# Rebuilding the opening of a three-layer graph-attention kernel

### What does this kernel compute?

```python
mask = adjacency_matrix.astype(jnp.float32) + jnp.eye(n, dtype=jnp.float32) > 0
x = node_features
for l in range(attn_w.shape[0]):
    si = x @ attn_w[l, :d]
    sj = x @ attn_w[l, d:]
    scores = si[:, :, None] + sj[:, None, :] + attn_b[l]
    scores = jnp.where(scores >= 0, scores, 0.2 * scores)
    scores = jnp.where(mask, scores, -jnp.inf)
    attn = jax.nn.softmax(scores, axis=-1)
    agg = jnp.einsum('bij,bjd->bid', attn, x)
    h = layernorm(x + agg, g1[l], beta1[l])
    ff = jax.nn.gelu(h @ W1[l] + b1[l], approximate=False) @ W2[l] + b2[l]
    x = layernorm(h + ff, g2[l], beta2[l])
return x
...
x = _layernorm(x + _L0_gnn_ref(x, adj, ...), axis=-1)
```

### What was edited?

In the slot in which `v` is unit 0, TensorE's list is replaced by `opening`: the spreading of unit 1's s_j moves ahead of the four aggregations, and 6 and 40 transposes of the identity, written to a PSUM bank that holds nothing yet, are put in. 36 more follow the spreading of unit 0's s_j one slot earlier. VectorE makes unit 1's scores and shifts ahead of unit 0's reciprocals and first residual, not between its two residuals. GpSimd waits for unit 0's complete h before it splits unit 1's x, and it splits W2 after that, not ahead of unit 0's reciprocal deviations.

```diff
@@ gpsimd, slot
-                if v and v.is_first():
-                    weight_lo(1)
                 if v:
                     rstd_of(v.at, 0, moments1, mv1, var1, rstd1, rstd1_set, 4)
...
+                if v and v.is_first():
+                    pool.wait_ge(h_set, v.at + UNIT)
                 if w:
                     split_x(w)
+                if v and v.is_first():
+                    weight_lo(1)
@@ tensor
+            def keep_busy(count):
+
+                for _ in range(count):
+                    nc.tensor.transpose(ps_hid[F1_BANKS - 1][:, 0:P], ident[:, :], ident[:, :])
+
             pe.wait_ge(ident_set, 3)
 
+            def opening(v, w):
+
+                turn_prob(v, 0)
+                turn_prob(v, 1)
+                keep_busy(6)
+                turn_prob(v, 2)
+                turn_prob(v, 3)
+                spread_sj(w)
+                for t in range(NT):
+                    aggregate(v, t)
+                keep_busy(40)
+                turn_h(v, 0)
+                turn_h(v, 1)
+
             def slot(old, prev, u, v, w, n):
+                if v and v.is_first():
+                    opening(v, w)
+                    return
...
                     if w and k == 3:
                         spread_sj(w)
+                        if w.is_first():
+                            keep_busy(36)
@@ vector, slot
+                    if v and v.is_first() and k == 2:
+                        for t in range(NT):
+                            scores(w, t)
+                        shifts(w)
...
                     if v and k == 3:
                         reciprocals(v)
                         residual1(v, 0)
                         moments(v.at, 0, y1_set, y1_row, stats1, mv1, moments1)
-                    if w and k == 3:
+                    if w and k == 3 and not (v and v.is_first()):
                         scores(w, 0)
                         scores(w, 1)
-                    if w and k == 4:
+                    if w and k == 4 and not (v and v.is_first()):
                         scores(w, 2)
                         scores(w, 3)
                         shifts(w)
```

### Where does the old version spend its time?

How to read it: one execution, slowest core, us unless ns; L and a number is a source line. 1 busy time by engine, 2 the same in 40 slices (tenths; PEclk the granted TensorE clock), 3 DMA queues, 4 the chain that set the end, 5 groups by cost and what they waited for, 6 DMA issues and landing times.

```text
span 1641.5 us, 34697 instructions
## 1 busy us (share of the span) xinstructions
PE 1541.5 (94%) x10560; PEld 1407.8 (86%) x10560; DVE 1379.7 (84%) x3646; ACT 1233.7 (75%) x2095; POOL 963.1 (59%) x1457
## 2 busy tenths in 40 slices
PE   3899999999999999999999999999999999999996
PEld 3788988898889888898888888888888888888895
DVE  5688888888888888888888888888888998898975
ACT  5678877887787777777777777777787788778863
POOL 3356565656465655554555455555666676767676
PEclk9899999999999999999999999999999999999998
DMA  7523222322221231112111211221222212221221
GB/s 228 161 78 116 79 102 92 111 83 101 94 91 65 78 117 53 63 67 78 53 65 65 78 53 65 76 93 53 69 87 78 78 65 94 76 90 65 65 65 52
DMA packets 72939, 137.12 MB, mean 84 GB/s; under 512 B 7216, under 2 KB 44976, under 8 KB 72752
## 3 DMA queue, kind: packets, MB, share of 16 engines
q1 hardware_dynamic: 72752, 134.90, 24.1%
HBM read 101.33 MB, written 33.55 MB: 82 GB/s over the span
## 4 chain that ended last, share of the span: by engine, by line
PE 33%; DVE 31%; issue 22%; ACT 7%; POOL 3%; DMA 2%; DVEq 1%; SPq 0%; ACTq 0%; POOLq 0%
PE ps_hid L755 13%; PE ps_acc L819 8%; DVE score L897 5%; PE ps_turn L769 5%; DVE hid_lo L976 5%; PE ps_acc L796 4%; DVE h L962 4%; PE ps_turn L831 3%; ACT hid L661 3%; DVE stats L939 2%; ACT hid_hi L668 2%; DVE mv L943 2%; DVE h L956 2%; POOL rstd L458 2%; DVE ps_acc L956 1%
## 5 line engine op out<-in xcount | busy, mean ns | idle before, releaser
L819 PE MATMUL ps_acc<-w_hi,hid_hi 128*128 128x256 f32 x1536 | 439.9, 286 | 3.0 <-DVE hid_lo L976 2.0
L819 PE MATMUL ps_acc<-w_hi,hid_lo 128*128 128x256 f32 x1536 | 434.7, 283 | 0.0
L819 PE MATMUL ps_acc<-w_lo,hid_hi 128*128 128x256 f32 x1536 | 432.3, 281 | 0.0
L456 POOL TENSOR_TENSOR var<-mv,eps_t 128x2 f32<-128x2 f32 x224 | 59.6, 266 | 573.0 <-DVE mv L943 572.9
L661 ACT ACTIVATE hid<-ps_hid,b_col 128x512 f32<-128x512 f32 x384 | 261.6, 681 | 118.9 <-PE ps_hid L755 118.9
L976 DVE TENSOR_TENSOR hid_lo<-hid,hid_hi 128x512 fp32r<-128x512 f32 x384 | 276.7, 740 | 48.3 <-ACT hid_hi L668 47.6
L755 PE MATMUL ps_hid<-ht_hi,w_hi 128*128 128x512 f32 x768 | 315.9, 411 | 0.0
L755 PE MATMUL ps_hid<-ht_hi,w_lo 128*128 128x512 f32 x768 | 304.6, 397 | 0.0
L755 PE MATMUL ps_hid<-ht_lo,w_hi 128*128 128x512 f32 x768 | 304.5, 396 | 0.0
L819 PEld LDWEIGHTS ps_acc<-w_hi,hid_hi 128*128 128x128 f32 x1536 | 290.2, 189 | 5.1 <-DVE hid_lo L976 2.6
L819 PEld LDWEIGHTS ps_acc<-w_lo,hid_hi 128*128 128x128 f32 x1536 | 292.4, 190 | 0.0
(11 more groups left out here) (74 smaller groups left out, 3397.0 us busy)
## 6 DMA issues: line engine op xcount, KB each, us to landing
adj_t<-in_adj SPq DMA_DIRECT2D x16, 1024.0 KB, 6.5
x_mid<-x_new SPq DMA_DIRECT2D x32, 512.0 KB, 2.6
x_t<-x_mid SPq DMA_DIRECT2D x32, 512.0 KB, 3.6
no_edge<-masks SPq DMA_DIRECT2D x32, 512.0 KB, 3.3
x_res<-x_mid SPq DMA_DIRECT2D x32, 512.0 KB, 4.5
x_t<-in_x SPq DMA_DIRECT2D x16, 512.0 KB, 4.1
masks<-no_edge SPq DMA_DIRECT2D x16, 512.0 KB, 3.1
x_res<-in_x SPq DMA_DIRECT2D x16, 512.0 KB, 5.1
```

The lines of the kernel that those rows point to most:

```text
L456: tt(var[:, s], mv[:, s, 1], eps_t[:, s], ALU.add).then_inc(signal, steps(1, of))
L819: mm = nc.tensor.matmul(ps_acc[pair][:, half * D:(half + 1) * D], g[:, k, cols], w[:, k, :], start=(n == 0), stop=(n == len(terms) - 1))
```

### How fast was the old version?

| What | Before |
|---|---|
| Median of 3 runs | 1641.86 us |
| Profiled execution, its time and its span | 1643.32 us, 1641.5 us |
| TensorE matmuls busy | 1541.5 us (94%) |
| VectorE busy | 1379.7 us (84%) |
| ScalarE busy | 1233.7 us (75%) |
| GpSimd busy | 963.1 us (59%) |
| TensorE busy in 20 to 40 us and in 40 to 50 us | 12.88 us, 3.09 us |

### What happened to the run time?

Run time stayed within half a per cent, up by 0.21%.

The changed kernel takes 1645.49 us (median of 20 runs, 1644.86 to 1648.23), beside 1641.91 us of the kernel before (20 runs, 1640.32 to 1645.78). The ratio is 1.0021, with a 95% interval of 1.0014 to 1.0028: slower, and outside the range that was given.

What follows compares the result with a forecast made beforehand. The opening was held bound by one chain through TensorE and VectorE to the first FFN; gains of about 4.2, 1 and 1.5 to 2 us, less some 2 us, net 5 us carried to the end: 1636.8 us, range 1632.5 to 1641.

Steps and rivals of the forecast that it cites:

- some 2 us are lost: Dot products of unit 2 behind h, beside GpSimd's x_lo and weight split: some 2 us given back before unit 1's turnings.
- warm, its 48 matmuls take about 2 x 2.8 us and end near 34.3: Aggregation of unit 0 on TensorE: at full clock its 48 matmuls take about 2 x 2.8 us, ending near 34.3.
- the 28.7 that was forecast: Start of unit 0's aggregation, about half a microsecond later because the spreading of s_j ahead waits for the last dot product.
- the second residual, forecast at 34.5: Unit 0's second residual on VectorE, no longer behind unit 1's scores: starts near 34.5 instead of 38.70, about 4.2 us gained.
- warm turnings give 1.5 to 2 us: TensorE on the way to the second FFN block, which began at 54.60 before: warm turnings gain 1.5 to 2 us.
- The warning that the clock might fall in the gaps near 22 to 28 us: TensorE's idle gaps in the opening may let the clock fall, leaving only about 2 us of gain.
- about 2 us left: The gain that remains of the net 5 us if the clock falls in the opening's idle gaps.
- The strongest way to a loss that the prediction named: Cold-clock fillers (40 at 0.25 us, 10 us) run past h and delayed weight split disturbs VectorE: 1644 us; slower given 0.05.
- the 1 us of the forecast: Two pairs of row operations on h, 1.48 us and a like time, shrink to 0.89 with GpSimd held: 1 us.
- its 0.89 us: Time of a pair of row operations on h taken as free of GpSimd, forecast for both pairs.

### Why was the prediction wrong?

**The main cause: one long GpSimd instruction moved onto VectorE's dot products.** The change put the split of W2 (4.54 us on GpSimd) behind h, where VectorE makes the first dot products of unit 2, and the turned probabilities of unit 1 wait behind those in VectorE's list. In the changed kernel the first dot lasted 4.37 us, from 47.25 to 51.62, against 0.48 us before, and ended 0.28 us behind the split. The six dots took 7.6 us (47.25 to 54.87) where they had taken 2.3, and TensorE idled 4.32 us. This move, with x_lo's wait for h, put into the old kernel by itself cost 5.4 us (1648.31 against 1642.91 us). With the split alone back at its old place, and x_lo left behind h, the changed kernel took 1642.27 us, ratio 0.9995 (0.9985 to 1.0004): the loss was gone. With the split kept behind h but started only after the dots, the changed kernel took 1639.93 us, ratio 0.9983 (0.9975 to 0.9992) to the kernel before, where the change as made has 1.0021. So the collision turned a gain of some 3 us into a loss of 3.6.

**The collision was seen, and mis-sized.** The prediction had "some 2 us are lost", from a dot that took 0.85 us beside GpSimd and was read as half speed. It was not slow but waiting. In the kernel before, that dot had begun at 21.30, GpSimd's x_lo had run since 17.89 for 3.99 us, to 21.88, and the dot ended at 22.15, right behind it:

```profile
17.89 3.99 POOL L450 TENSOR_TENSOR x_lo<-x_t,x_hi 128x1024 fp32r<-128x1024 f32 x1 [4.59 <-ACT x_hi L634]
```

In the changed kernel the dot began 0.45 us behind the head of the split and had to wait for the rest of it, 51.34 - 47.25 = 4.1 us. That made it 3.9 us longer. The five dots behind it, which met the self-loop additions and the first of the additions of b2, took 1.4 us more than before. The loss is 5.3 us, not 2.

The Trainium skill ("SBUF — State Buffer", section "SBUF: two separate sides") says that VectorE and GpSimd share a port pair that is an exclusive lock, held for the whole instruction, and that of VectorE's operations those in a 2-port performance mode are caught, and against a GpSimd operation that reads SBUF also those with two SBUF inputs. The traces agree for the second kind: the dot, which reads `x_t` and `attn_w_bc` from SBUF, ended 0.28 us behind the split, which reads `w_stage` and `w_hi` there, while beside GpSimd's work operations that read one input from PSUM kept their time (`pt_lo` two in 1.28 us, against 1.27 with GpSimd idle).

**The aggregation was not warm.** The step "warm, its 48 matmuls take about 2 x 2.8 us and end near 34.3" failed. The first 36 fillers raised the granted clock, but it fell to 0.50 (1.2 GHz) in the gap of 2.31 us ahead of the second turnings, in which TensorE waited for `pt_lo` behind the dots of unit 1. The 48 matmuls then took 8.0 us (29.73 to 37.71), 2.4 more than assumed, and also started 1 us later than the 28.7 that was forecast: the last dot of unit 1 ended near 28.9 and the spreading of s_j ran cold (1.12 us for four). So the second residual, forecast at 34.5, began at 37.98, only 0.72 us before its old 38.70 instead of 4.2. The step "warm turnings give 1.5 to 2 us" on the way to the second FFN block failed as well: h's eight turnings took 1.43 us instead of 1.97, but then the granted clock was 0.50 again (48 to 50 us), and the first FFN block ran at 0.63 us a matmul, as before. The warning that the clock might fall in the gaps near 22 to 28 us was right. Its price of "about 2 us left" held for h, which was turned 1.73 us sooner, but not for the end.

**The fillers bought nothing that can be measured.** Without all 82 the changed kernel took 1645.73 us, ratio 1.0017 (1.0008 to 1.0026), against 1.0021 (1.0014 to 1.0028) with them. That holds with the collision in place; without it they were not left out. The strongest way to a loss that the prediction named, at 1644 us, had two halves. Fillers on a cold clock that run past h did not happen: the last 40 took 4.53 us and ended 2.17 us before h was turned. The other half, that the delayed weight split disturbs VectorE, is what happened. The 1644 us came near the measured 1645.49 with one of its two halves alone.

**What held.** With GpSimd kept away from h, the pair of row operations of 1.48 us took 0.87, and the one of 1.26 us too: the 1 us of the forecast. The forecast had its 0.89 us from a pair that it took as free of GpSimd. GpSimd's reciprocal deviations ran beside that pair until 39.05, and it reads an accumulator in PSUM, so that the size came out right was in part luck. With unit 1's scores moved ahead, the second residual began 0.1 us behind the last aggregation matmul, not 1.6 us as before. And from the second FFN block on, a lag is carried: 3.24 us at unit 2, 3.4 us at 1018 us, beside 3.6 us in the medians. That is also why a late TensorE start of 2.55 us counted in full, with 0.7 us more for three matmuls at half rate after the idle.

What stays open: how much more a clock held at 2.4 GHz through the gaps at 22 to 29 us would give was not tried. Of the 5.4 us that GpSimd's part cost by itself, its trace has 3.6 us from the opening and 1.6 us from a late fall of the clock near 1104 us. Such a fall also stands in the trace of the fastest kernel, with the split after the dots, so it is not shown to come from the moved split.

### What carries over to other kernels?

When a VectorE operation takes longer beside GpSimd, compare its end with the end of GpSimd's instruction before calling it a slowdown: if they coincide, as here, the price in another place is the whole remaining length of the instruction that it will meet. Before moving long GpSimd work out of one stage's way, look at what VectorE does where it lands. In the kernel before, the old place stood beside operations that read PSUM, unit 1's scores, and these kept their 0.69 us with the split running:

```profile
33.42 4.59 POOL L439 TENSOR_TENSOR w_lo<-w_stage,w_hi 128x2048 fp32r<-128x2048 f32 x1 [6.46 <-ACT w_hi L594]
...
35.67 0.69 DVE L897 CUSTOM_DVE_ANT_0 score<-ps_sj,no_edge 128x512 f32<-128x512 f32 x1
```

That place cost these scores nothing, but once the rest of the opening was faster it held back GpSimd's own reciprocal deviations by 1.1 us. A wait that holds the long instruction back until the short, critical ones are through can be worth more than an early start: 1639.93 us here, against 1642.27 with the early split, though these two intervals overlap.

### What did the hardware show that was not expected?

- The wait for the other engine's SBUF access stands inside the VectorE instruction's duration (4.37 us for a 0.48 us dot), with 0.0 us of idle before it: busy shares and wait lists hide it.
- It works both ways. VectorE's split of W1 began at 17.38 us and took 2.29; GpSimd's x_lo, begun 0.5 us later, took 3.99 us, against 2.35 at 41.67 us of the same kernel.
- The granted clock could not be read ahead of its first record: in the kernel before that is at 34.0 us, and the windows view gives 1.00 for 20 to 40 us, while 24 aggregation matmuls there took 5.50 us and 24 later ones 2.80. In the changed kernel, whose clock had risen and fallen once, the row gives 0.50 for the same work. The rate of the matmuls themselves was the safer reading.
- When the clock rises again varied by run: the same aggregation, started at 29.73 us, ended at 37.71 in the changed kernel, and started at 29.80, at 36.38 in a kernel whose only edit acts later.
- The clock fell again late, near 1103 us, in the profiled executions of three of the six kernels, the slowest and the fastest among them, and each fall went with some 1.5 us, as much as many a change is worth.
